# Down and right sweeps of a spatial recurrence: eight products a line instead of nine, with PSUM filled by ScalarE

## The chip, the cores and the metric

One core of a Trainium2 chip runs the whole program as one launch. Its engines work side by side: PE (TensorE, the matrix products, with PEld for its weight loads), DVE (VectorE), ACT (ScalarE), POOL (GpSimd) and SP (SyncE, which here only issues DMAs). The metric is the device time of one execution in microseconds (us); lower is better.

## The reference, cut to what matters

The input is `x`, 4 images of 48 channels, 256 x 256. An attention layer (L0) and a gated feed-forward layer with an 8 x 8 Fourier filter (L3) stand before and after two recurrent layers, L1 and L2, and these two are what the change touches. Each is four sweeps over the image, in which a line depends on the line before it:

```python
def _conv1d(x, w, b):              # x: (batch, channel, position along the line); 5 taps
    y = jax.lax.conv_general_dilated(x, w, window_strides=(1,), padding=[(2, 2)], ...)
    return y + b[None, :, None]

def step(w, b):
    def f(carry, inp):
        nxt = inp + _conv1d(carry, w, b)
        return (nxt, nxt)
    return f
...
_, d_rest = jax.lax.scan(step(down_w, down_b), xs[0], xs[1:])        # down, row by row
...
_, u_rest = jax.lax.scan(step(down_w, down_b), D[Hh - 1], seq)       # up, back over the rows
...
_, r_rest = jax.lax.scan(step(right_w, right_b), ws[0], ws[1:])      # right, column by column
...
_, l_rest = jax.lax.scan(step(left_w, left_b), R[Ww - 1], R[Ww - 2::-1])   # left, back
```

So a line is the input line plus a 5-tap convolution, 48 channels to 48, of the line before. There are 256 lines in down and in right, 255 in up and in left. Between layers the image is normalised in groups and the residual is added.

## The kernel before

**A line on the chip.** Two neighbouring positions stand under each other, so that 48 channels take 96 partitions (`C2`) and a line of one image 128 columns (`PAIRS`); 4 images make 512 columns. The 5 taps become three products with shifted columns (`k` = 0, 1, 2), with weights 96 x 96. For accuracy both the line and the weights are split into a rounded part and a remainder, `high` and `low` (F32R), and a product is made of three: weights high by line high, weights low by line high, weights high by line low. That is 3 x 3 = 9 matmuls for a half line of 256 columns (`Chain.conv`, L273). A line is cut into two half lines, the two *chains* c = 0, 1 (images 0 and 1, images 2 and 3), so that PE can work on one chain while DVE finishes the other: 18 matmuls a line. The bias rides on an extra partition of ones.

**Down, up and right.** The nine matmuls of a half line fill a PSUM tile (`sum`, four of them in turn). Then `Chain.add` on DVE adds the input line twice: L320 writes the rounded sum (`high`), L321 the full sum (`lines`, or `state` in up), and L324 makes one quarter of the remainder `low`. POOL makes the other three quarters of `low` (`Chain.take_rest`, L331), in one instruction of 96x128 and one of 96x256 a line. PE waits for `rounded` ahead of a half line and for `rest` (and `half_rest`) ahead of its last three matmuls.

**Left** is done otherwise already (`Chain.filled_back`): ACT copies the input line into PSUM ahead (`fill`, L637), the matmuls accumulate onto it, DVE makes `high` (L338) and `low` (L340) straight from PSUM (`Chain.split`), and ACT copies the full line out (`keep_state`, L644). POOL adds the line to the residual image (L730), DVE measures statistics of it (L136). In layer 2 ACT also repacks the image for the last phase (L655).

**Blocks.** Input lines come in blocks of 16 (`BLK`): `wide[k]`, two buffers, is loaded by SP. In down a block is 3072 packets of 1 KB (two DMAs of 1536 KB: partitions 0 to 47, then 48 to 95) and ACT normalises it in place (L443, four instructions of 96x2048). In right a block is two DMAs of 2048 and 1024 KB in 32 KB pieces. Finished lines of a block go out in one DMA of 3072 KB. In up, ACT puts the finished line into the output image (L436).

**Order.** All is written by hand: each engine runs its own program, semaphores join them, and each engine, and SP's queue, works strictly in its written order. `norm_phase` comes ahead of each layer; it turns the statistics into `scale` and `shift` and splits the weights (L185, L187).

Of the kernel before, what the change touches and what calls it, by code (L numbers as in the profile page):

```python
# [78 lines left out]
LOWER = slice(0, 32)  # L79

# [15 lines left out]
def row_parts(name, t, hb, tile):  # L96
# [10 lines left out]
    return [(block[part], v[part]) for part in (UPPER, LOWER)]  # L107

# [30 lines left out]

def norm_phase(nc, stats, group_avg, scale, shift, taps=()):  # L140


    with Phase(nc, "gn") as ph:
# [11 lines left out]
        raw = [ph.sb(f"taps{k}", [C2 + 1, 3, C2]) for k in range(len(taps))]  # L155
# [3 lines left out]
        @block.sync  # L159
        def _(sp):  # L160
            for (dram, _, _), tile in zip(taps, raw):
                sp.dma_start(tile[:, :, :], dram).then_inc(taps_in, 16)

        @block.vector
        def _(dve):
# [16 lines left out]
            if taps:  # L182
                dve.wait_ge(taps_in, 16 * len(taps))
            for k, (_, high, low) in enumerate(taps):
                nc.vector.tensor_copy(high[:, :, :], raw[k][:, :, :]).then_inc(split, 1)  # L185
                dve.wait_ge(split, k + 1)
                nc.vector.tensor_tensor(low[:, :, :], raw[k][:, :, :], high[:, :, :], ALU.subtract)  # L187

        @block.tensor
        def _(pe):  # L190
            pe.wait_ge(vec, 5)
            nc.tensor.matmul(pm[0:C2, 0:B], group_avg[:, :], mv[:, :, 0], start=True, stop=True).then_inc(summed, 1)
            pe.wait_ge(vec, 9)
            nc.tensor.matmul(pv[0:C2, 0:B], group_avg[:, :], spread[:, :], start=True, stop=True).then_inc(summed, 1)

        @block.scalar
        def _(act):
            act.wait_ge(summed, 2)
            nc.scalar.activation(std[:, :], pv[0:C2, 0:B], ACT.Sqrt, bias=eps[:, :]).then_inc(rooted, 1)
# [11 lines left out]
STEPS = 2 * H - 1  # L211


class Chain:
# [6 lines left out]
    def __init__(self, nc, ph):  # L221
        self.nc, self.ph = nc, ph
        self.high = ph.sb("high", [C2 + 1, RING, B, PITCH], F32R)
        self.low = ph.sb("low", [C2 + 1, RING, B, PITCH], F32R)
        self.sums = [ph.ps(f"sum{k}", (128, 1024)) for k in range(DEPTH)]
        self.cleared, self.flagged = ph.sem("cleared"), ph.sem("flagged")
# [3 lines left out]
        self.stepped = [ph.sem(f"stepped{c}") for c in range(CHAINS)]  # L230
        self.rest = [ph.sem(f"rest{c}") for c in range(CHAINS)]
        self.half_rest = ph.sem("half_rest")

    def line(self, t):

        return self.sums[t % DEPTH][0:C2, ROW // 2:ROW // 2 + ROW]

    def half_line(self, t, c):
        return self.sums[t % DEPTH][0:C2, ROW // 2 * (1 + c):ROW // 2 * (2 + c)]

    def high_of(self, t, b0, nb):
        return self.high[0:C2, t % RING, b0:b0 + nb, 1:1 + PAIRS]

    def low_of(self, t, b0, nb):
        return self.low[0:C2, t % RING, b0:b0 + nb, 1:1 + PAIRS]

    def clear(self, pool):
        g = self.nc.gpsimd
        g.memset(self.low[:, :, :, :].bitcast(F32), 0.0).then_inc(self.cleared, 1)
        g.memset(self.high[0:C2, :, :, :].bitcast(F32), 0.0).then_inc(self.cleared, 1)  # L250
        pool.wait_ge(self.cleared, 2)
        g.memset(self.high[C2:C2 + 1, :, :, :].bitcast(F32), 1.0).then_inc(self.cleared, 1)
        pool.wait_ge(self.cleared, 3)

        g.memset(self.high[C2:C2 + 1, RING - 1, :, :].bitcast(F32), 0.0).then_inc(self.cleared, 1)
        for c in range(CHAINS):
            pool.wait_ge(self.conved[c], 1)
        g.memset(self.high[C2:C2 + 1, RING - 1, :, :].bitcast(F32), 1.0).then_inc(self.flagged, 1)

    def conv(self, pe, t, r, c, taps, filled=False, first=False, after_plain=True):  # L260

        w_high, w_low = taps
        if not first:
            pe.wait_ge(self.rounded[c], t)
        n = 0
        for w, x in ((w_high, self.high), (w_low, self.high), (w_high, self.low)):
            if x is self.low and not first:
                pe.wait_ge(self.rest[c], t)
                if c == 0 and after_plain:
                    pe.wait_ge(self.half_rest, t)  # L270
            for k in range(3):
                kk = C2 + 1 if k == 1 else C2
                mm = self.nc.tensor.matmul(self.half_line(r, c), w[0:kk, k, :],  # L273
                                           x[0:kk, (r - 1) % RING, 2 * c:2 * c + 2, k:k + PAIRS],
                                           start=(n == 0 and not filled), stop=(n == 8),
                                           skip_group_check=filled)
                n += 1
        mm.then_inc(self.conved[c], 1)

    def plain_there(self, pe, taps):  # L280
        pe.wait_ge(self.cleared, 4)
        for r in range(BLK):
            if r == RING:
                pe.wait_ge(self.flagged, 1)
# [1935 lines left out]
```

## Time and profile before

| what | value |
|---|---|
| median of 3 runs | 9964.6 us (9959.47 to 9966.01) |
| the profiled execution: time | 9973.78 us |
| the profiled execution: span | 9972.0 us |
| busy share of the span | PE 93%, DVE 76%, POOL 48%, ACT 33% |
| mean granted TensorE clock | 0.962 |

The eight sweeps fill the span from 2265 to 7068 us but for about 90 us. The busy share of PE is that of pipelined matmuls: one matmul shows some 285 ns, but in the sweeps a new one starts about every 121 ns, so that the time of a stretch divided by its number of matmuls says more than the busy time.

### The profile page before, as it was taken

To read this page: it belongs to the slowest core of one execution; us is meant where nothing else is said; L and a number is where in the kernel's file an instruction comes from. 1 tells how busy PE (TensorE), PEld (TensorE's weight loads), DVE (VectorE), ACT (ScalarE), POOL (GpSimd) and SP (SyncE) were. 2 spreads that over 40 slices of the span, in tenths; PEclk is the share of its full clock that TensorE was granted. 3 is DMA by queue.
4 is the path that set the end of the run, shared out by engine and by line. 5 is a ranking of instruction groups with operands and counts; after the bars stand their busy time and mean duration, and the time that the engine had idled before them with its cause. 6 is when DMAs were issued, how large, how long until landed. Compare 5 with 4: busy or idle time off the path is not lost. (4 is left out here: it accounts for less than half of the span.)

```text
span 9972.0 us, 200872 instructions
## 1 busy us (share of the span) xinstructions
PE 9323.6 (93%) x67960; PEld 8668.0 (87%) x67960; DVE 7562.5 (76%) x17507; ACT 3296.0 (33%) x3571; POOL 4806.1 (48%) x4443
## 2 busy tenths in 40 slices
PE   6999789998999899997999989988599999999989
PEld 5999756668999899997999989988599999999954
DVE  7778256556888688997888868877688888889844
ACT  2233155541235400442225510277433333333300
POOL 3555134434555455775555545656355455545500
PEclk9999699998999999998999999999799999999999
DMA  6553068787855555686865555499688888878889
GB/s 202 167 170 122 9 171 204 191 188 140 179 137 177 164 177 177 205 273 149 177 146 170 178 168 178 163 284 287 154 129 132 131 132 131 134 125 135 130 272 361
DMA packets 1187610, 1725.21 MB, mean 173 GB/s; under 512 B 833082, under 2 KB 1080192, under 8 KB 1109632
## 3 DMA queue, kind: packets, MB, share of 16 engines
q1 hardware_dynamic: 1187040, 1718.09, 68.2%
q8 instruction: 299, 4.90, 0.2%
q14 instruction: 271, 2.22, 0.1%
HBM read 845.92 MB, written 578.81 MB: 143 GB/s over the span
## 5 line engine op out<-in xcount | busy, mean ns | idle before, releaser
L273 PE MATMUL du_sum<-du_high,sw_down_high 96*96 96x256 f32 x6132 | 1082.4, 285 | 70.4 <-DVE du_high L320 43.2
L273 PE MATMUL du_sum<-du_low,sw_down_high 96*96 96x256 f32 x6132 | 1116.8, 291 | 0.2
L273 PE MATMUL du_sum<-du_high,sw_down_low 96*96 96x256 f32 x6132 | 1075.0, 284 | 1.8 <-issue 1.8
L730 POOL TENSOR_TENSOR rl_wide<-rl_wide,rl_state 96x512 f32<-96x512 f32 x510 | 843.1, 1653 | 391.7 <-ACT rl_state L644 391.7
L1813 PE MATMUL gf_four<-gf_full_high,l_w_hid_full_high 128*128 128x256 f32 x3072 | 884.4, 288 | 52.0 <-DMA gf_left<-gf_full_high 45.8
L273 PEld LDWEIGHTS du_sum<-du_high,sw_down_high 96*96 96x96 f32 x6132 | 828.8, 164 | 79.1 <-DVE du_high L320 45.0
L968 POOL TENSOR_TENSOR gf_full_low<-gf_sums,gf_full_high 96x2080 fp32r<-96x2080 f32 x128 | 595.9, 4656 | 614.0 <-DVE gf_hid_a L1897 609.0
L331 POOL TENSOR_TENSOR du_low<-du_lines,du_high 96x128 fp32r<-96x128 f32 (+1 forms) x1024 | 614.7, 600 | 570.1 <-DVE du_lines L321 570.1
L1813 PE MATMUL gf_four<-gf_full_low,l_w_hid_full_high 128*128 128x256 f32 x3072 | 869.7, 283 | 4.7 <-DMA gf_left<-gf_full_low 4.7
L1813 PE MATMUL gf_four<-gf_full_high,l_w_hid_full_low 128*128 128x256 f32 x3072 | 873.3, 284 | 0.0
L331 POOL TENSOR_TENSOR rl_low<-rl_lines,rl_high 96x128 fp32r<-96x128 f32 (+1 forms) x1024 | 614.1, 600 | 535.4 <-DVE rl_lines L321 535.4
L1813 PE MATMUL gf_four<-gf_left,l_w_hid_left_twice 128*128 128x256 f32 x3072 | 871.0, 284 | 0.0
L1813 PE MATMUL gf_four<-gf_left,l_w_hid_left_low 128*128 128x256 f32 x3072 | 869.6, 283 | 0.0
L331 POOL TENSOR_TENSOR du_low<-du_state,du_high 96x128 fp32r<-96x128 f32 x1020 | 613.2, 601 | 521.9 <-DVE du_state L321 521.9
L962 POOL TENSOR_TENSOR gf_sums<-gf_block 96x520 f32<-96x520 f32 x512 | 602.0, 1205 | 524.9 <-DVE gf_hid_a L1897 517.3
L273 PEld LDWEIGHTS du_sum<-du_high,sw_down_low 96*96 96x96 f32 x6132 | 829.1, 164 | 2.0 <-issue 2.0
L273 PEld LDWEIGHTS du_sum<-du_low,sw_down_high 96*96 96x96 f32 x6132 | 793.5, 163 | 32.3 <-issue 1.1
L436 ACT COPY du_wide<-du_state 96x512 f32<-96x512 f32 x510 | 626.5, 1228 | 507.3 <-DVE du_state L321 507.3
L1279 POOL TENSOR_TENSOR co_low<-co_raw,co_high 128x2880 fp32r<-128x2880 f32 x64 | 508.4, 7943 | 523.5 <-ACT co_high L1271 523.5
L637 ACT COPY rl_sum<-rl_lines 96x512 f32<-96x512 f32 x510 | 325.7, 639 | 1195.9 <-DVE rl_lines L321 1195.9
L1297 PE MATMUL co_x_rest<-co_high,co_pair 128*96 128x432 f32 x2048 | 709.8, 360 | 0.0
L968 POOL TENSOR_TENSOR va_full_low<-va_block,va_full_high 96x1300 fp32r<-96x1300 f32 x128 | 383.7, 3013 | 561.1 <-ACT va_full_high L918 561.1
(230 smaller groups left out, 25463.5 us busy)
## 6 DMA issues: line engine op xcount, KB each, us to landing
co_raw<-in_x_chunks SPq DMA_DIRECT2D x64, 1728.0 KB, 7.0
du_wide<-x SPq DMA_DIRECT2D x64, 1536.0 KB, 20.7
up<-du_wide SPq DMA_DIRECT2D x128, 768.0 KB, 12.4
down<-du_lines SPq DMA_DIRECT2D x28, 3072.0 KB, 27.5
right<-rl_lines SPq DMA_DIRECT2D x28, 3072.0 KB, 19.5
rl_wide<-up SPq DMA_DIRECT2D x32, 2048.0 KB, 8.5
rl_wide<-x SPq DMA_DIRECT2D x32, 2048.0 KB, 16.2
x<-rl_wide SPq DMA_DIRECT2D x32, 2048.0 KB, 10.9
```

The source lines that it names most:

```text
L273: mm = self.nc.tensor.matmul(self.half_line(r, c), w[0:kk, k, :], x[0:kk, (r - 1) % RING, 2 * c:2 * c + 2, k:k + PAIRS], start=(n == 0 and ...
L331: self.nc.gpsimd.tensor_tensor(self.low_of(r, 2 * c, nb), state[:, 0:nb], self.high_of(r, 2 * c, nb), ALU.subtract)\
L436: nc.scalar.copy(result(k, r), by_sub_block(state[:, (TURN + r) % DEPTH])).then_inc(placed, 1)
L637: nc.scalar.copy(ch.line(t), lines[n % 2][:, at].rearrange("p b n -> p (b n)")).then_inc(ch.filled, 1)
L730: nc.gpsimd.tensor_tensor(at, at, by_sub_block(row), ALU.add).then_inc(placed, 1)
L962: last = g.tensor_tensor(self.sums4[:, 4 * t:4 * t + 4, :], d[x], d[y], op)
L968: g.tensor_tensor(self.full["low"][u % self.slots][0:C2, :, :], rows, self.full["high"][u % self.slots][0:C2, :, :], ALU.subtract).then_in ...
L1279: nc.gpsimd.tensor_tensor(low[n % SPLITS][:, :, :], raw[n % RAW_TILES][:, 1:NR, :], high[n % SPLITS][:, 1:NR, :], ALU.subtract)\
L1297: nc.tensor.matmul(s[0:C2, 0:REACH * (hi - lo)], w, high[:, y:y + REACH, lo:hi], start=begin and at == a, stop=end and at == a + 1)
L1813: mm = nc.tensor.matmul(four[tile][t // 2][:, (t % 2) * HN:(t % 2 + 1) * HN], w[0:k, t, 128 * tile:128 * tile + 128], px[0:k, 4 * t + 2 * ...
```

## The change

- A tile's unused partitions are put to work. `high` gets 128 partitions: 96 as before and partitions 64 to 95 once more in partitions 96 to 127 (`TWICE`, `AGAIN`). To this end the weights produce 128 output rows, PSUM is filled with 128 rows, and each input block is loaded with 32 rows twice (`rows_again`, `cols_again`: one more DMA a block).
- The weights that meet `high` carry the high part in rows 0 to 95 and, for the doubled rows, the low part in rows 96 to 127. What is left of weights low by line high are rows 0 to 63 of three taps. The first two taps are done in one product from a new tile `pair`: rows 0 to 63 of `high` and, in partitions 64 to 127, the same rows one column on. The third stays a product with 64 rows. So a half line of down and right has 3 + 1 + 3 + 1 = 8 matmuls instead of 9; up and left keep 9.
- In all four sweeps ACT now fills PSUM with the input line (`fill`, 3 lines ahead, in left 2) and copies the full line out (`keep`). DVE only makes `high` and `low` (`split_line`). `add`, `take_rest` and POOL's share of `low` are gone.
- In down and right ACT makes the lower half of `pair` (`own_rows`), POOL the upper (`shifted_rows`), for each half line.
- In down, POOL normalises the next block in 16 pieces of 128x512, spread over the first 12 lines of a block, one or two a line (`PIECES_AT`); ACT does this only for the first block. `wide` has three buffers in down. `norm_phase` loads and splits more weights.

The core of the diff (the last two pieces are the loops of SP and of POOL in down):

```diff
+def rows_again(t, hb, tile):
+    v = tile.rearrange("p (k s) -> p k s", s=B * SUB)
+    return t[:, :, :, hb, 1].rearrange("w h c s -> c (w h) s")[TWICE.start - C:TWICE.stop - C], v[AGAIN]
...
+    def conv_wide(self, pe, t, r, c, taps, first=False):
+        if not first:
+            pe.wait_ge(self.rounded[c], t)
+        for k in range(3):
+            self.product(r, c, taps.on_high[:, k, :], self.high, FULL, k)
+        self.product(r, c, taps.third[:, taps.third.shape[1] - 1, :], self.high, PAIRED, 2)
+        if not first:
+            pe.wait_ge(self.rest[c], t)
+        for k in range(3):
+            self.product(r, c, taps.on_low[:, k, :], self.low, C2 + 1, k)
+        if not first:
+            pe.wait_ge(self.beside[c], t)
+            pe.wait_ge(self.shifted[c], t)
+        self.product(r, c, taps.pair[:, :], self.pair, FULL, 0, last=True).then_inc(self.conved[c], 1)
...
-    def add(self, dve, t, r, c, row_in, row_out, view):
-        dve.wait_ge(self.conved[c], t + 1)
-        total = view(self.half_line(r, c).rearrange("p (b n) -> p b n", b=2))
-        self.nc.vector.tensor_tensor(view(self.high_of(r, 2 * c, 2)), total, row_in, ALU.add).then_inc(self.rounded[c], 1)
-        self.nc.vector.tensor_tensor(view(row_out), total, row_in, ALU.add).then_inc(self.stepped[c], 1)
...
+    def fill(self, act, t, r, n, line_view, row):
+        if not isinstance(t, int) or t >= DEPTH:
+            act.wait_ge(self.copied, t - DEPTH + 1)
+        self.nc.scalar.copy(line_view(self.line(r, n)), row).then_inc(self.filled, 1)
+
+    def keep(self, act, t, r, n, line_view, row):
+        for c in range(CHAINS):
+            act.wait_ge(self.rest[c], t + 1)
+        self.nc.scalar.copy(row, line_view(self.line(r, n))).then_inc(self.copied, 1)
...
+    def own_rows(self, act, t, r, c):
+        b = slice(2 * c, 2 * c + 2)
+        act.wait_ge(self.rounded[c], t + 1)
+        self.nc.scalar.copy(self.pair[0:PAIRED, 0, b, 1:1 + PAIRS], self.high[0:PAIRED, r % RING, b, 1:1 + PAIRS])\
+            .then_inc(self.beside[c], 1)
+
+    def shifted_rows(self, pool, t, r):
+        for c in range(CHAINS):
+            b = slice(2 * c, 2 * c + 2)
+            pool.wait_ge(self.rounded[c], t + 1)
+            self.nc.gpsimd.tensor_copy(self.pair[PAIRED:FULL, 0, b, 0:PAIRS], self.high[0:PAIRED, r % RING, b, 1:1 + PAIRS])\
+                .then_inc(self.shifted[c], 1)
...
+            for n in range(NB):
+                if n + WIDES < NB:
+                    sp.wait_ge(ch.filled, BLK * n + BLK)
+                    load(n + WIDES)
+                if n < LAST:
+                    sp.wait_ge(ch.copied, BLK * n + BLK)
+                    store(n)
...
+            for t in range(TURN):
+                n, r = t // BLK, t % BLK
+                ch.shifted_rows(pool, t, t)
+                if n + 1 < NB and r < NORM_STEPS:
+                    pool.wait_ge(ch.shifted[1], t + 1)
+                    for piece in PIECES_AT[r]:
+                        norm(n + 1, piece)
+                    pool.wait_ge(normed, BLK * n + PIECES_AT[r][-1] + 1)
```

`norm` waits for `loaded` of the block ahead of its piece 0. The instructions move as follows.

PE, the first lines of down in layer 1; `sum0` and `sum1` are the PSUM tiles of two lines. Before, one line of two half lines and the start of the next:

```order
L273 MATMUL du16098_sum0<-du16098_high,sw16023_down_high 96x256 x3
L273 MATMUL du16098_sum0<-du16098_high,sw16023_down_low 96x256 x3
L273 MATMUL du16098_sum0<-du16098_low,sw16023_down_high 96x256 x3
L273 MATMUL du16098_sum0<-du16098_high,sw16023_down_high 96x256 x3
L273 MATMUL du16098_sum0<-du16098_high,sw16023_down_low 96x256 x3
L273 MATMUL du16098_sum0<-du16098_low,sw16023_down_high 96x256 x3
```

The same line in the change:

```order
L320 MATMUL du16121_sum0<-du16121_high,dn16024_down_on_high 128x256 x3
L320 MATMUL du16121_sum0<-du16121_high,dn16024_down_third 128x256
L320 MATMUL du16121_sum0<-du16121_low,dn16024_down_on_low 128x256 x3
L320 MATMUL du16121_sum0<-du16121_pair,dn16024_down_pair 128x256
L320 MATMUL du16121_sum0<-du16121_high,dn16024_down_on_high 128x256 x3
L320 MATMUL du16121_sum0<-du16121_high,dn16024_down_third 128x256
L320 MATMUL du16121_sum0<-du16121_low,dn16024_down_on_low 128x256 x3
L320 MATMUL du16121_sum0<-du16121_pair,dn16024_down_pair 128x256
```

A line has 16 matmuls where it had 18, and the last one of a half line reads `pair`, which ACT and POOL write.

POOL, the start of down in layer 1 in the change (before, two subtractions L331 of 96x128 and 96x256 stood here for each line):

```order
L410 COPY du16121_pair<-du16121_high 64x2x128 x2
L595 ISA
L595 TENSOR_SCALAR du16121_wide1<-du16121_wide1,all49_scale,all49_shift 128x8x64
L410 COPY du16121_pair<-du16121_high 64x2x128 x2
L595 TENSOR_SCALAR du16121_wide1<-du16121_wide1,all49_scale,all49_shift 128x8x64
L410 COPY du16121_pair<-du16121_high 64x2x128 x2
L595 TENSOR_SCALAR du16121_wide1<-du16121_wide1,all49_scale,all49_shift 128x8x64 x2
```

The copies of line 0 come first; then piece 0 of the next block, which waits for that block's load, stands ahead of the copies of line 1.

ACT, the start of right in layer 1 in the change (before, ACT had nothing there until the turn to left, where L637 and L644 took turns):

```order
L379 COPY rl24996_sum2<-rl24996_wide0 128x512
L402 COPY rl24996_pair<-rl24996_high 64x2x128
L379 COPY rl24996_sum3<-rl24996_wide0 128x512
L402 COPY rl24996_pair<-rl24996_high 64x2x128
L385 COPY rl24996_lines0<-rl24996_sum0 96x512
L402 COPY rl24996_pair<-rl24996_high 64x2x128
L379 COPY rl24996_sum0<-rl24996_wide0 128x512
```

Four ACT instructions now stand in every line of down and right, two of which PE waits for within the line.

## Rows read from the trace of the kernel before

**Rows 1.** The page: the span.

```profile
span 9972.0 us, 200872 instructions
```

**Rows 2.** Windows: us; busy (count) of PE, PEld, DVE, ACT, POOL; clock; DMA; GB/s.

```profile
2265.00:2865.00 600.00, 577.04 (x4626) 567.35 (x4626) 458.72 (x1280) 130.46 (x66) 307.88 (x513) 0.97 0.76 157
...
3454.00:4032.00 578.00, 571.16 (x4610) 562.22 (x4610) 457.91 (x1279) 1.37 (x3) 306.72 (x512) 0.99 0.50 173
...
6390.00:7068.00 678.00, 601.65 (x4588) 595.31 (x4586) 537.88 (x1258) 513.81 (x742) 422.16 (x256) 0.92 0.86 267
```

**Rows 3.** Windows within layer 1's down, up, right and left.

```profile
2600.00:2840.00 240.00, 240.00 (x1952) 236.28 (x1950) 194.10 (x542) 56.45 (x28) 130.22 (x217) 1.00 0.77 170
2900.00:3400.00 500.00, 499.95 (x4054) 490.37 (x4053) 402.46 (x1126) 276.12 (x225) 270.69 (x450) 1.00 0.55 175
3500.00:3900.00 400.00, 400.00 (x3252) 393.79 (x3251) 323.40 (x903) 0.00 (x0) 216.38 (x362) 1.00 0.51 180
4100.00:4500.00 400.00, 400.00 (x3295) 400.00 (x3294) 387.46 (x915) 196.18 (x366) 302.41 (x184) 1.00 0.81 273
```

**Rows 4.** Timeline of right: start, us, engine, line, instruction [idle before <-releaser].

```profile
3700.18 0.53 PE L273 MATMUL rl_sum<-rl_low,sw_right_high 96*96 96x256 f32 x3
...
3700.74 0.42 DVE L320 TENSOR_TENSOR rl_high<-rl_sum,rl_wide 96x256 fp32r<-96x256 f32 x1 [0.34 <-PE rl_sum L273]
```

**Rows 5.** Timeline of DVE in left, layer 1.

```profile
4202.19 0.42 DVE L338 CAST rl_high<-rl_sum 96x256 fp32r<-96x256 f32 x1
4202.65 0.42 DVE L340 TENSOR_TENSOR rl_low<-rl_sum,rl_high 96x256 fp32r<-96x256 f32 x1
```

**Rows 6.** ACT's groups of instructions: line, tiles, shape, count, busy us, mean ns, idle.

```profile
L637 ACT COPY rl_sum<-rl_lines 96x512 f32<-96x512 f32 x510 | 325.7, 639 | 1195.9 <-DVE rl_lines L321 1195.9
L644 ACT COPY rl_state<-rl_sum 96x512 f32<-96x512 f32 x510 | 296.7, 582 | 349.6 <-DVE rl_low L340 274.6 <-issue 68.7
...
L888 ACT COPY gf_block<-gf_block 96x130 f32<-96x130 f32 x60 | 16.8, 279 | 0.0
...
L436 ACT COPY du_wide<-du_state 96x512 f32<-96x512 f32 x510 | 626.5, 1228 | 507.3 <-DVE du_state L321 507.3
```

**Rows 7.** Timeline of ACT in left, layer 2, where it has no wait.

```profile
6802.35 0.69 ACT L637 COPY rl_sum<-rl_lines 96x512 f32<-96x512 f32 x1
6802.98 0.58 ACT L644 COPY rl_state<-rl_sum 96x512 f32<-96x512 f32 x1
6803.46 1.13 ACT L655 COPY rl_px<-rl_wide 96x512 f32<-96x512 f32 x1
```

**Rows 8.** Windows: first half of a block's load, its second half, a store.

```profile
2584.00:2592.00 8.00, 8.00 (x67) 7.89 (x66) 6.40 (x18) 0.00 (x0) 4.28 (x7) 1.00 1.14 129
2593.00:2600.00 7.00, 7.00 (x59) 6.91 (x58) 5.52 (x16) 0.00 (x0) 3.76 (x7) 1.00 1.15 218
2529.50:2536.60 7.10, 7.10 (x60) 6.98 (x59) 5.84 (x17) 5.57 (x3) 3.74 (x7) 1.00 1.11 448
```

**Rows 9.** POOL's groups of instructions, shapes kept apart.

```profile
L730 POOL TENSOR_TENSOR rl_wide<-rl_wide,rl_state 96x512 f32<-96x512 f32 x510 | 843.1, 1653 | 391.7 <-ACT rl_state L644 391.7
L962 POOL TENSOR_TENSOR gf_sums<-gf_block 96x520 f32<-96x520 f32 x512 | 602.0, 1205 | 524.9 <-DVE gf_hid_a L1897 517.3 <-ACT gf_block L890 7.4 <-POOL gf_full_low L968 0.2
...
L331 POOL TENSOR_TENSOR rl_low<-rl_lines,rl_high 96x256 fp32r<-96x256 f32 x512 | 349.8, 683 | 310.1 <-DVE rl_lines L321 310.1
...
L258 POOL MEMSET du_high<- 1x520 f32 x2 | 1.1, 526 | 8.7 <-PE du_sum L273 8.7
...
L936 POOL MEMSET gf_zero<- 96x130 f32 x1 | 0.2, 209 | 86.6 <-POOLq L56 86.6
```

**Rows 10.** Timeline of layer 1's start, and of the turn from down to up.

```profile
2258.89 0.46 DVE L187 TENSOR_TENSOR sw_down_low<-gn_taps,sw_down_high 97x288 fp32r<-97x288 f32 x1
...
2261.47 19.70 SPq L379 DMA_DIRECT2D du_wide<-x  x4
...
2865.31 0.42 DVE L320 TENSOR_TENSOR du_high<-du_sum,du_lines 96x256 fp32r<-96x256 f32 x1 [1.85 <-ACTq L434]
```

More of the change, by code:

```diff
@@ L248, in clear @@
         g = self.nc.gpsimd
[L249 to L255, printed above, removed]
+        g.memset(self.pair[:, :, :, :].bitcast(F32), 0.0)
@@ L263, in conv, with product @@
+    def product(self, r, c, w, x, rows, at, last=False):
+        return self.nc.tensor.matmul(self.half_line(r, c, w.shape[-1]), w[0:rows], x[0:rows, (r - 1) % x.shape[1], 2 * c:2 * c + 2, at:at + PAIRS],
+                                     start=False, stop=last, skip_group_check=True)
+    def conv_wide(self, pe, t, r, c, taps, first=False):
         if not first:
             pe.wait_ge(self.rounded[c], t)
[L265 to L270, printed above, removed]
-            for k in range(3):
[L272 to L277, printed above, removed]
@@ new lines, in fill_back @@
+            def fill_back(i, k, r, first=False, last=False):
+                if first and k == 0:
+                    act.wait_ge(ch.copied, H)
+                if r == BLK - 1 and not (first and k == 0) and not (last and k == 1):
+                    act.wait_ge(back_in[k], 48 * i + 48 * k)
+                if last and k == 1 and r == BLK - 1:
+                    row = last_line
+                elif r == BLK - 1:
+                    row = lines[k][:, BLK - 1]
+                else:
+                    row = lines[1 - k][:, BLK - 2 - r]
+                ch.fill(act, TURN + BLK * (2 * i + k) + r, TURN + r, FULL, by_column, row[:, :, :])
@@ L438, in _ @@
[L438 to L444 removed]
+                            act.wait_ge(ch.copied, H)
@@ new lines, in back @@
+                            for ahead in range(1, AHEAD_THERE):
+                                fill_back(0, 0, ahead, first)
+                            nc.scalar.copy(last_line[:, :, :], lines[1][:, BLK - 1]).then_inc(turned, 1)
+                            nc.scalar.copy(result(0, 0), by_sub_block(lines[1][0:C2, BLK - 1])).then_inc(turned, 1)
+                            act.wait_ge(turned, 2)
+                        at = BLK * k + r + AHEAD_THERE
+                        over = at >= 2 * BLK
@@ new lines, in keep_there, with there @@
+            def keep_there(i, k, r, first=False):
+                if r == 0 and not first:
+                    act.wait_ge(stored[k], 16 * i)
+                ch.keep(act, BLK * (2 * i + k) + r, r, C2, by_column, lines[k][:, r])
+            def there(i, first=False, last=False):
+                for k in range(2):
+                    for r in range(BLK):
+                        at, t = BLK * k + r + AHEAD_THERE, BLK * (2 * i + k) + r
+                        ends = last and k == 1 and r == BLK - 1
+                        if not ends:
+                            ch.own_rows(act, t, r, 0)
+                        if not (last and at >= 2 * BLK):
+                            fill_there(0 if first and at < 2 * BLK else i + at // (2 * BLK), at // BLK % 2, at % BLK)
+                        if not ends:
+                            ch.own_rows(act, t, r, 1)
+                        keep_there(i, k, r, first)
```

479 lines of the change are left out of this document (247 added, 232 removed).

## The prediction

> **What bounds the kernel now.** The span is 9972.0 us [rows 1]; the sum below is made against the profiled time of 9973.8 us, 9.2 us above the median of 9964.6, and the forecast is given at the median. I read first the stretches in which the change works. In right, 400 us hold 3252 matmuls, so a line of 18 takes 400 x 18 / 3252 = 2.214 us; in down it is 240 x 18 / 1952 = 2.213, in up 2.220, in left 2.185 [rows 3]. PE is busy all the time there and the granted clock is 1.00, the upper level of 2.4 GHz. Left is the clean case: 2.185 / 18 = 0.1214 us a matmul with nothing between. Down, up and right lose 0.03 us a line on top of it. So PE's count of matmuls sets the pace in all sweeps but left of layer 2, which takes 678 us at a clock of 0.92 [rows 2] for reasons that the change doesn't touch.
>
> Next I asked what stands close behind PE. In right the DMA engines are busy 0.50 of the time, in down 0.76 at less throughput (157 against 173 GB/s) [rows 2]: the 1 KB packets of down's loads are slow. The first half of a block's load moves 129 GB/s, the second 218, a store 448, all with the engines full [rows 8]. So down has a second bound close by, right has not.
>
> **The change, part by part.**
>
> *Right.* 16 matmuls at 0.1214 are 1.942 us a line. I take 1.95, if nothing else is late. DVE: L338 and L340 start 0.46 apart and the second takes 0.42 [rows 5]: 0.88 us a half line, 1.76 a line, below 1.95. The loop from matmul to matmul: DVE begins 0.56 us after the first of the last three matmuls [rows 4], which is 0.56 - 2 x 0.121 = 0.32 after the last one began; with L338's 0.42 the rounded line is there at 0.74. PE has by then the other chain's eight matmuls to do, until 9 x 0.121 = 1.09. `low` is ready at 0.32 + 0.46 + 0.42 = 1.20 and is wanted after four products, at 1.57. `pair` is wanted at 1.09 + 7 x 0.121 = 1.94, so ACT and POOL have 1.94 - 0.74 = 1.2 us for their copies. All of it is early.
>
> ACT is new in this loop: `fill` as L637, 0.64 us, `keep` as L644, 0.58, and two `own_rows` of 64x256. No such copy is in the trace; it lies between 0.28 (L888, 130 columns) and 0.58 (512 columns) [rows 6], about 0.38 on the line between them. Together 0.64 + 0.58 + 0.76 = 1.98 us, more than 1.95. But where ACT never waits, its instructions overlap: L637 shows 0.69 and the next starts after 0.63, L644 shows 0.58 and the next starts after 0.48 [rows 7]. With 0.06 to 0.1 off each, four instructions take about 1.65 us, at the upper end (0.58 for a copy, no overlap) 2.38. I take 1.65: hidden behind PE.
>
> So right gains 256 x (2.214 - 1.95) = 68 us a layer. Against it stands a longer start: line 0 waits for a third DMA of 1 MB and for ACT's first fill, some 5 us. Net 63, in two layers **126 us**. The 7 MB that a block now moves in 16 x 1.95 = 31 us are 226 GB/s, while left moves 273 [rows 3]: hidden.
>
> *Up* keeps 18 matmuls and loses what made it slower than left. DVE has four operations a line instead of five, and POOL's part goes. ACT's `fill` 0.64 and `keep` into the image, L436's 1.23 [rows 6], are 1.87, below 2.19. A line of 2.19 gives 255 x 0.03 = 8 us, less some 2 at the turn, where `fill` must wait for the last `keep`; that turn shows a wait of 1.85 already [rows 10]. In two layers **12 us**. If ACT's two copies were not to overlap, it would still be nothing lost.
>
> *Down* has the same PE saving, 256 x 0.26 = 67 us, but two things grow there.
>
> First, DMA. A load of 3.15 MB takes 1.57 / 0.129 + 1.57 / 0.218 = 12.2 + 7.2 = 19.4 us; the rows loaded twice add 1.05 MB of the same packets: 4.8 us at 218 GB/s, 8.1 us at 129. With a store of 3.15 / 0.448 = 7.0 us [rows 8] a block needs 31.2 to 34.5 us of full DMA engines; PE needs 16 x 1.95 = 31.2. Both rates are rates of this very load; I take the slow one, since the added DMA reaches only 32 partitions, the narrowest of the three. The fast end would come from its source, the rows that the second half has just read.
>
> The Trainium skill bears on this: "SBUF — State Buffer", section "Door 1: The DMA port swizzle", says that partitions 64 to 127 lie on 8 of the 16 ports that DMA uses, as 0 to 63 do, so that a transfer into 96 to 127 has half of them. By it the first half of the load (partitions 0 to 47, 8 ports) is slow and the second (48 to 95, 12 ports) faster, as the row shows; the added DMA has 8, and the slow rate holds. By the fast rate the sum would be 2 x 56 us lower.
>
> Second, POOL. It now copies two half lines of 64x256 a line and, in 12 of 16 lines, normalises 16 pieces of 128x512 (scale and shift from memory). Neither is in the trace. Below, a memset of 520 columns takes 0.53 and of 130 0.21 [rows 9]: 0.31 for 256 columns, 0.52 for 512. Above, an operation with two sources takes 0.68 for 256 columns and 1.65 for 512 (L730; L962, without its strides, 1.21 for 520) [rows 9]. These have one source: half of L962's growth over L331, (1.205 - 0.683) / 264 = 2.0 ns a column, is 1.0 ns, with some 0.17 fixed. That gives 0.43 for a copy and, at 0.70, a piece. With 24 waits on its own results at 0.06 each (twice the 0.03 between the last matmul's end and DVE's start [rows 4]), the 12 lines cost 24 x 0.43 + 16 x 0.70 + 1.4 = 22.9 us, below PE's 12 x 1.95 = 23.4: just hidden. At the upper end it is 24 x 0.68 + 16 x 1.65 + 1.4 = 44.1 us, and a copy queued behind a piece holds PE's eighth product.
>
> Down then goes by its loads. They start at 2261.5 [rows 10]; a load takes 19.4 + 8.1 = 27.5 us. POOL meets the wait for block 1 ahead of line 1's copies, so line 2 starts when two loads are in, at 2316.5. Then 15 blocks at 34.5 and one at PE's 31.2 end at 2865, where down ends now (2865.3) [rows 10]. The gain of PE is eaten whole: **0**. At the fast end (24.2 us a load, blocks at 31.2) it ends at 2309.9 + 499 = 2809, 56 earlier. PE's waits of some 3 us a block may lower its clock for a while, as the 0.92 of layer 2's left [rows 2] has it; while the loads set the pace, slower matmuls only shorten the next wait.
>
> *Left* keeps its instructions: 0. *norm_phase* has eight small loads instead of three and some ten more DVE operations of 0.3 to 0.5 us (L187: 0.46) [rows 10]: 5 us a layer, **-10**.
>
> Sum: 126 + 12 + 0 - 10 = **128 us**; 9973.8 becomes 9846, at the median **9837 us**.
>
> **The rivals.**
>
> *Down gains too.* The doubled rows come at the fast rate and POOL is as cheap as taken: 2 x 56 more, about 9725; with some POOL lateness 9745. For it: those rows were just read. Against it: every other narrow 1 KB transfer here is slow.
>
> *ACT becomes the bound* in right. If its four instructions do not overlap, because each starts with a semaphore, a line takes 1.98 plus four gaps of 0.03, 2.1 us: right gains 256 x 0.11 - 5 = 24 a layer instead of 63, and the time is 9837 + 78 = 9915. Rows 7 speak against it.
>
> *POOL becomes the bound of down*: the other side. At two-source prices a block takes 44.1 + 4 x 1.95 = 51.9 us, down ends at 2316.5 + 15 x 51.9 + 31.2 = 3126, 261 us later: 9837 + 522 = 10359. It decides where down loses the 64 us a layer that the rest gains, 64 / 15 = 4.3 us a block, at 38.8 us: with a copy at 0.5, a piece of 1.08 us. The Trainium skill's "GPSIMD Engine Reference", section "Engine selection", calls GpSimd's one-input operations roughly line-rate and its two-input ones about half as fast as VectorE's, which speaks against this rival; L331 of this trace (0.68 against DVE's 0.42 for the same columns) agrees with the second half; the first no row here shows.
>
> **How the numbers follow.** Chances: the forecast 0.48, down gains too 0.25, ACT 0.13, POOL 0.14. The range 9730 to 9950 leaves out the dear end of POOL (0.11) and the far half of the cheap case. A measurement tells apart about 0.2%, 20 us: faster than 9945 with 0.84, within 0.04, slower than 9985 with 0.12.
>
> **What would show it.** Right, 578 us now [rows 2], should come down to about 515, PE busy throughout, matmuls 0.121 apart, clock 1.00. Up should show left's 2.19 a line. Down should show DMA engines near full, waits of some 3 us once in a block, and about the same 600 us. Wrong it is if right keeps a line above 2.05 (look at what `pair` waits for), if pieces on POOL show over 1 us, or if the third DMA of a load runs at over 200 GB/s.

## The result, and the profile after

The changed kernel takes 13872.3 us (median of 4 runs, 13863.6 to 13886.5) where the kernel before took 9964.9 in the same comparison (4 runs): ratio 1.3925, 95% interval 1.3908 to 1.3941. It is slower by 39%, where the prediction had 1% less.

The page of the changed kernel: the span, and TensorE's granted clock in 40 slices of 347 us.

```profile
span 13884.7 us, 205088 instructions
...
PEclk9996997555555555589555555555569799999999
```

The slices at 5 are down, up and right of the two layers. The windows below answer [rows 2, 3]; columns as there. The first four lie within down, up, right and left of layer 1, the other three are the whole of down and right of layer 1 and of left of layer 2.

```profile
2400.00:2800.00 400.00, 400.00 (x1393) 322.02 (x1392) 146.85 (x348) 163.43 (x348) 136.90 (x264) 0.50 0.44 92
3600.00:4600.00 1000.00, 1000.00 (x3582) 821.61 (x3582) 336.67 (x796) 334.27 (x398) 0.00 (x0) 0.50 0.35 92
4900.00:5900.00 1000.00, 1000.00 (x3479) 804.94 (x3479) 368.10 (x870) 407.77 (x870) 173.16 (x435) 0.50 0.33 97
6000.00:6500.00 500.00, 500.00 (x4137) 500.00 (x4136) 478.45 (x1136) 246.38 (x460) 381.45 (x230) 1.00 0.77 258
2300.00:3480.00 1180.00, 1173.64 (x4083) 944.71 (x4083) 431.02 (x1020) 478.61 (x1018) 386.33 (x751) 0.50 0.43 89
...
4808.00:5981.00 1173.00, 1173.00 (x4082) 944.34 (x4082) 431.57 (x1020) 477.16 (x1018) 203.49 (x511) 0.50 0.33 98
10304.00:10976.00 672.00, 598.29 (x4583) 592.13 (x4582) 535.21 (x1253) 514.05 (x741) 420.28 (x254) 0.92 0.84 265
```

Right takes 1000 x 16 / 3479 = 4.60 us a line (before 2.21), down 400 x 16 / 1393 = 4.59, up 1000 x 18 / 3582 = 5.03; left is about what it was, 500 x 18 / 4137 = 2.18, and 672 us in layer 2 (before 678). Counted from its second line, a down of 574 us and a right of 567 have become 1180 and 1173. PE is busy all the time in each of them: no other engine keeps it waiting. But the clock is 0.50, the lower level of 1.2 GHz, in down, up and right, and 1.00 in left. The weight loads (PEld) are busy only 80 to 82% of the time, in left all of it.

A line of right, on PE and then on PEld (the changed kernel's timeline), shows that the clock is only a part of it:

```profile
5300.36 0.84 PE L320 MATMUL rl_sum<-rl_high,sw_right_on_high 128*128 128x256 f32 x3
5301.13 0.58 PE L320 MATMUL rl_sum<-rl_high,sw_right_third 64*128 64x256 f32 x1
5301.64 1.01 PE L320 MATMUL rl_sum<-rl_low,sw_right_on_low 97*128 97x256 f32 x3
5302.44 0.41 PE L320 MATMUL rl_sum<-rl_pair,sw_right_pair 128*128 128x256 f32 x1
5302.66 0.84 PE L320 MATMUL rl_sum<-rl_high,sw_right_on_high 128*128 128x256 f32 x3
```

```profile
5301.13 0.28 PEld L320 LDWEIGHTS rl_sum<-rl_high,sw_right_third 64*128 64x128 f32 x1 [0.22 <-issue]
5301.64 0.71 PEld L320 LDWEIGHTS rl_sum<-rl_low,sw_right_on_low 97*128 97x128 f32 x3 [0.22 <-issue]
5302.23 0.33 PEld L320 LDWEIGHTS rl_sum<-rl_pair,sw_right_pair 128*128 128x128 f32 x1
```

`pair` begins 0.22 before the next `on_high`: that is a matmul's step at this clock, 0.213 in the mean. From `on_high` to `third` it is 0.77 for three, 0.13 too much, from `third` to `on_low` 0.51 for one, 0.30 too much, and from `on_low` to `pair` 0.80 for three, 0.16 too much. PEld is idle for 0.22 ahead of `third` and of `on_low`, and waits for nothing ("issue"). From 97 to 128 rows, at `pair`, it has no such pause. So PE runs dry where it goes from 128 rows to the one product with 64, and where it comes back. This way there and back is called an *excursion* below. A half line takes 2.30 us where 8 x 0.213 would be 1.70: an excursion costs 0.59 us at the lower clock.

What the prediction had feared of ACT and POOL does not show here, where PE needs 4.6 us a line: their new instructions take about what it had taken for them (E1 and E7 show what POOL does at the upper clock). The changed kernel's groups (mean ns as the last number before the second bar):

```profile
L402 ACT CAST rl_pair<-rl_high 64x256 fp32r<-64x256 f32 x1020 | 412.9, 405 | 1361.1 <-DVE rl_high L394 1328.7 <-issue 32.2
L410 POOL CAST du_pair<-du_high 64x256 fp32r<-64x256 f32 x1020 | 403.9, 396 | 1522.1 <-DVE du_high L394 1521.7
L595 POOL TENSOR_SCALAR du_wide<-du_wide,all_scale,all_shift 128x512 f32<-128x512 f32 x480 | 367.8, 771 | 56.7 <-DMA du_wide<-x 20.2
```

### The profile page after: what moved, and what is told of

The parts are those of the page before. It is cut to its first block and busy times, and to the rows that moved or that the text cites. A ratio compares the mean times of both kernels' runs of the same rounds, so it can differ in the third digit from the quotient of the medians.

```text
span 13884.7 us, 205088 instructions
## 1 busy us (share of the span) xinstructions
PE 13182.1 (95%) x65944; PEld 11210.7 (81%) x65944; DVE 7413.5 (53%) x16007; ACT 5203.2 (37%) x8049; POOL 4147.0 (30%) x3899
## 5 line engine op out<-in xcount | busy, mean ns | idle before, releaser
L394 DVE CAST du_high<-du_sum 128x256 fp32r<-128x256 f32 x2044 | 868.5, 425 | 3214.9 <-PE du_sum L320 3214.9
L320 PE MATMUL du_sum<-du_low,dn_down_on_low 97*128 97x256 f32 x6132 | 2058.5, 470 | 0.0
L320 PEld LDWEIGHTS du_sum<-du_low,dn_down_on_low 97*128 97x128 f32 x6132 | 1457.2, 317 | 458.2 <-issue 458.2
L320 PE MATMUL du_sum<-du_high,dn_down_on_high 128*128 128x256 f32 x6132 | 1721.0, 415 | 65.8 <-ACT du_sum L379 65.8
L320 PE MATMUL du_sum<-du_high,dn_down_third 64*128 64x256 f32 x4084 | 1620.0, 497 | 0.0
L320 PEld LDWEIGHTS du_sum<-du_high,dn_down_on_high 128*128 128x128 f32 x6132 | 1546.4, 330 | 67.0 <-ACT du_sum L379 61.6
L320 PEld LDWEIGHTS du_sum<-du_high,dn_down_third 64*128 64x128 f32 x4084 | 1018.6, 308 | 458.2 <-issue 458.2
L320 PE MATMUL rl_sum<-rl_low,sw_right_on_low 97*128 97x256 f32 x3072 | 1031.7, 470 | 0.0
L396 DVE TENSOR_TENSOR rl_low<-rl_sum,rl_high 96x256 fp32r<-96x256 f32 x2044 | 860.7, 421 | 70.2
L320 PE MATMUL rl_sum<-rl_high,sw_right_on_high 128*128 128x256 f32 x3072 | 862.2, 415 | 27.2 <-ACT rl_sum L379 27.2
```

Of the source, the lines that this page charges most:

```text
L320: return self.nc.tensor.matmul(self.half_line(r, c, w.shape[-1]), w[0:rows], x[0:rows, (r - 1) % x.shape[1], 2 * c:2 * c + 2, at:at + PAIR ...
L394: self.nc.vector.tensor_copy(high[0:n], total).then_inc(self.rounded[c], 1)
L396: self.nc.vector.tensor_tensor(low[0:C2], total[0:C2], high[0:C2], ALU.subtract).then_inc(self.rest[c], 1)
```

## The experiments

Theory: the products with 64 rows among products with 97 and 128 are the cause, by the pause of each excursion and by the clock that goes with it. Rivals: a product of the new form is dear by its size or operands, not by the change of rows; and the low clock has its own cause, so that only the pauses are the change's.

**E1: the third product padded to 128 rows.**

```diff
-        self.third = ph.sb(f"{name}_third", [PAIRED, thirds, n], F32R) if wide else None
+        self.third = ph.sb(f"{name}_third", [FULL, thirds, n], F32R) if wide else None
...
+                    nc.vector.memset(t.third[PAIRED:FULL, :, :].bitcast(F32), 0.0)
...
-        self.product(r, c, taps.third[:, taps.third.shape[1] - 1, :], self.high, PAIRED, 2)
+        self.product(r, c, taps.third[:, taps.third.shape[1] - 1, :], self.high, FULL, 2)
```

> The changed kernel, but every product with the weights `third` runs over 128 rows, of which rows 64 to 127 meet weights of zero: same result, same number of matmuls, no matmul of 64 rows. Theory A (a matmul of 64 rows among matmuls of 97 and 128 makes PE run dry at each change, 0.59 us a half line, and with these gaps the clock stays at its lower level): no gaps, clock 0.96, about 9840 us, 9730 to 9950, right's line at 1.95 us. Theory B (PE waits for the copies into `pair`, or other waits within a half line): 13870 us, lines of 4.60 us. Theory C (128 output columns, accumulated onto PSUM that ACT filled, run slowly): 13870 us. Theory D (the gaps are small, the sweeps only never leave the low clock in which they start): 9840 us too.

Measured: 9824.7 us (4 runs) against 9963.7, ratio 0.9862, interval 0.9846 to 0.9879. Down, up and right of layer 1, and right of layer 2 (windows of E1):

```profile
2300.00:2829.00 529.00, 506.88 (x4050) 493.99 (x4051) 427.99 (x1012) 455.50 (x1009) 381.08 (x748) 0.99 0.94 195
2900.00:3380.00 480.00, 480.00 (x3997) 480.00 (x3996) 375.31 (x888) 388.74 (x444) 0.00 (x0) 1.00 0.68 200
3430.00:3921.00 491.00, 491.00 (x4057) 490.47 (x4056) 428.80 (x1014) 456.52 (x1012) 200.88 (x507) 1.00 0.70 227
...
5692.00:6244.00 552.00, 507.58 (x4080) 504.89 (x4079) 430.84 (x1019) 456.67 (x1017) 202.52 (x511) 0.96 0.64 204
```

Multiplying 64 rows of zeros more takes away 4048 us. At the upper clock right has 491 x 16 / 4057 = 1.936 us a line at 1.00, up 480 x 18 / 3997 = 2.162. So the 64-row product is the cause of the loss, by its pauses, the clock or both, and the rest of the change gains 1.4%.

**E2: one 64-row matmul of nine in a half line of left, in the kernel before.**

```diff
-                kk = C2 + 1 if k == 1 else C2
+                kk = C2 + 1 if k == 1 else 64 if filled and w is w_low and k == 0 else C2
```

> The kernel before, in which one of the nine matmuls of a half line of left (weights low, first tap) runs over 64 rows instead of 96; 32 rows of a remainder product are left out. No `pair`, 96 output columns. Left starts at the upper clock, straight from right. Theory A: the clock falls in left, a half line takes 9 x 0.213 + 0.59, a line 5.03 us as in the changed kernel's up; left of layer 1 goes from 558 to about 1280 us, the whole to about 11300 us. Theory D: the clock stays at 1.00, a line takes about 2.8 us, the whole about 10200 us. Theories B and C: left as it was, 9965 us.

Measured: 10182.2 us (one run; 32 rows of one product are left out). A window in left of layer 1, E2:

```profile
4100.00:4500.00 400.00, 400.00 (x2541) 316.94 (x2540) 314.12 (x705) 150.97 (x282) 228.53 (x142) 1.00 0.67 210
```

The line takes 400 x 18 / 2541 = 2.83 us instead of 2.185 [rows 3], 0.32 us an excursion, PEld falls to 79%, and the clock stays at 1.00. So the pause belongs to the change of rows: here there is no `pair`, and the outputs have 96 columns. Two excursions a line do not bring the clock down here.

**E3: the 64-row products of both half lines side by side** (one excursion a line instead of two; the third product is last in chain 0 and first in chain 1, in up too).

```diff
+        if c == 1:
+            third(False)
         for k in range(3):
             self.product(r, c, taps.on_high[:, k, :], self.high, FULL, k)
...
+        if c == 0:
+            mm = third(True)
```

> The changed kernel with its 64-row matmuls moved: last in a half line of chain 0, first in one of chain 1, in down, up and right, so that a line goes to 64 rows and back once instead of twice. Same products. Theory A: half of the gaps, 0.59 us less a line in 1534 lines, 12960 us if the clock stays low; about 10200 us if so few gaps let it rise. Theories B and C: 13870 us.

Measured: 11363.1 us (one run). Windows of E3 in down and in up, and its turn from down to up:

```profile
2400.00:2880.00 480.00, 478.70 (x3210) 413.75 (x3209) 339.31 (x803) 377.58 (x802) 309.41 (x600) 1.00 0.83 181
3000.00:4000.00 1000.00, 1000.00 (x4063) 898.98 (x4062) 381.05 (x902) 381.80 (x452) 0.00 (x0) 0.50 0.37 99
```

```profile
2915.20 0.28 PE L320 MATMUL du_sum<-du_pair,dn_down_pair 128*128 128x256 f32 x1
2917.87 1.00 PE L320 MATMUL du_sum<-du_high,dn_down_on_high 128*128 128x256 f32 x3 [2.39 <-ACT du_sum L391]
...
2919.45 1.65 PE L320 MATMUL du_sum<-du_high,dn_down_third 64*128 64x256 f32 x6
```

Most lines of down and right take 2.32 us (the mean of the first window, 2.39, has POOL's lines of two pieces in it): 16 x 0.1214 and 0.38, one excursion, though it holds two 64-row matmuls. In up an excursion holds six and costs 4.43 - 18 x 0.213 = 0.59 at the lower clock, as it does with one in the changed kernel. It is the change of rows that costs, not the product. But up fell to 0.50 where down had 1.00, and the rows show where: at the turn's pause of 2.4 us, after which it did not come back in up. Up, too, has one excursion a line, so their number alone does not decide whether the clock rises.

**E4: one 64-row matmul in a block** of 16 lines, else E1.

```diff
-        ... self.high, FULL, 2)
+        ... self.high, PAIRED if c == 0 and r % BLK == 8 else FULL, 2)
```

> As the kernel with 128 rows for `third`, but in one half line of each block of 16 lines (chain 0, line 8) of down and right the product runs over 64 rows again: 64 such matmuls in all. Theory A: each shows a gap of some 0.15 to 0.3 us at the upper clock, which does not fall; the whole within 20 us of the kernel without them. It shows what the change of rows costs by itself.

Measured: 9847.3 us (one run), clock 1.00 in right. The half line of E4 with the excursion:

```profile
3449.74 0.53 PE L321 MATMUL rl_sum<-rl_high,sw_right_on_high 128*128 128x256 f32 x3
3450.20 0.38 PE L321 MATMUL rl_sum<-rl_high,sw_right_third 64*128 64x256 f32 x1
...
3451.09 0.53 PE L321 MATMUL rl_sum<-rl_high,sw_right_on_high 128*128 128x256 f32 x3
```

It takes 1.35 us instead of 8 x 0.1214 = 0.97: 0.38 us for a lone excursion, more than the 0.15 to 0.3 expected. With 64 of them, 24 us, the kernel is 23 us above E1.

**E5: 64 rows only from block 4 on**, in down and right of E1.

```diff
-        with pe.Fori(1, NB) as i:
+        for blocks, rows in (((1, 4), FULL), ((4, NB), PAIRED)):
+            with pe.Fori(*blocks) as i:
...
```

> The padded kernel (E1, 9825 us), but in down and right the third product is padded to 128 rows only in blocks 0 to 3; from block 4 on it has 64 rows again, so the 64-row lines begin while the granted clock is 1.00. Up stays padded. Theory A (the two excursions a line to 64 rows themselves bring the clock down): after block 3 a line takes 4.60 us at a clock of 0.50, in 192 of 256 lines of four sweeps; right of layer 1 495 + 192 x (4.60 - 1.94) = 1006 us, down 540 + 192 x (4.60 - 2.12) = 1016, in all about 9825 + 4 x 495 = 11800 us. Theory D (the change's clock is low only because it was low when down began, and nothing in these lines lowers it): the clock stays 1.00 and a line costs 16 x 0.1214 plus two excursions of 0.326 (E2) to 0.39 (E4) us, 2.59 to 2.72 us; right 620 to 645 us, down 632 to 656, in all 10250 to 10350 us. Which of the two holds is seen at one place: right of layer 1 after its 64th line.

Measured: 10693.5 us (one run), neither of the two numbers. Windows of E5 in right of layer 1, and in right of layer 2 after its 64th line; then PE at that line.

```profile
3700.00:4190.00 490.00, 490.00 (x2901) 393.01 (x2901) 306.68 (x726) 340.56 (x726) 143.62 (x363) 1.00 0.49 158
...
6240.00:7110.00 870.00, 870.00 (x3028) 700.42 (x3027) 320.02 (x757) 351.97 (x754) 149.50 (x378) 0.50 0.32 94
```

```profile
6229.50 0.63 PE L321 MATMUL rl_sum<-rl_low,sw_right_on_low 97*128 97x256 f32 x3
6237.18 0.57 PE L321 MATMUL rl_sum<-rl_pair,sw_right_pair 128*128 128x256 f32 x1 [7.05 <-ACT rl_pair L404]
```

Right of layer 1 took 490 x 16 / 2901 = 2.70 us a line at 1.00 to its end (642 us in all), and both downs 663 and 666 us. Theory A as written falls: these lines do not lower the clock. Yet right of layer 2 took 870 x 16 / 3028 = 4.60 us a line at 0.50, from a pause of 7 us on. That gave a third theory, P: a pause lowers the clock, and lines with 64 rows never bring it back.

**E8: a pause made in down, and the pause of right taken away** (E5 with ACT's loop of right written out, as in E6).

```diff
...
+                if t == H // 2:
+                    pool.wait_ge(ch.shifted[1], t)
+                    for j in range(12):
+                        nc.gpsimd.memset(last_line[:, :, :], 0.0).then_inc(paused, 1)
+                        pool.wait_ge(paused, j + 1)
                 ch.shifted_rows(pool, t, t)
```

> E5 (10694 us; 64-row products in down and right from block 4 on), with ACT's loop of right written out as in E6, so that right of layer 2 has no pause of 7 us at its 64th line, and with one pause put into down: ahead of the copies of line 128 POOL writes 12 tiles of 128x512 that nobody reads (12 x 0.53 and their waits, some 7 us in which PE runs dry). Theory P (in E5 the lines with 64 rows held the clock at 1.00 as long as PE ran on; a pause brings it to 0.50, and these lines never bring it back): down has 2.70 us a line up to line 128 and 4.60 after it, 147 + 173 + 7 + 127 x 4.60 = 911 us instead of 663; right of layer 2 has no pause, keeps 1.00 and takes 642 us instead of 1010; in all 10694 + 2 x 248 - 368 = 10820 us. Rival L (the clock fell in layer 2's right for another reason than PE's pause): down keeps 2.70 us a line after its pause, 670 us, and right of layer 2 stays at 1010: 10710 us, or 10340 if the jump back itself was that reason.

Measured: 10814.2 us (one run), theory P's number. Windows of E8 in down ahead of the pause and after it, and in right of layer 2; then PE at the pause.

```profile
2460.00:2600.00 140.00, 140.00 (x831) 112.29 (x830) 87.52 (x207) 97.53 (x207) 81.53 (x156) 1.00 0.78 170
2625.00:3190.00 565.00, 565.00 (x1967) 455.09 (x1967) 207.15 (x491) 230.97 (x491) 181.41 (x356) 0.50 0.35 77
6720.00:7220.00 500.00, 500.00 (x2961) 401.09 (x2960) 312.88 (x741) 347.62 (x740) 147.21 (x370) 1.00 0.49 159
```

```profile
2618.84 0.58 PE L321 MATMUL du_sum<-du_pair,dn_down_pair 128*128 128x256 f32 x1 [4.51 <-POOL du_pair L412]
```

The same line takes 2.70 us ahead of one pause of 4.5 us and 4.60 for all of the 127 lines after it, in both layers (908 us a down); right of layer 2, now without a pause, takes 642 us at 1.00.

**E9: up, too, with 64 rows from block 4 on** (6 of 18 matmuls; E8 without the pause).

```diff
...
-                self.product(r, c, w[:, k, :], self.high, w.shape[0], k)
+                self.product(r, c, w[:, k, :], self.high, rows if w is taps.third else w.shape[0], k)
```

> E8 without the pause, and in up the three products of the third tile have 64 rows from block 4 on (6 of 18 matmuls of a line, as in the changed kernel; blocks 0 to 3 padded). Theory P: the clock is 1.00 when the 64-row lines of up begin, and stays: a line takes 2.163 + 2 x 0.385 = 2.93 us (0.385 us an excursion as in E5), up 551 + 191 x 0.77 = 698 us, in all 10694 - 368 + 2 x 147 = 10620 us. Rival A (with a third of the matmuls at 64 rows the lines lower the clock by themselves, as up of the changed kernel and of E3 could be read): 5.03 us a line, up 1100 us, 11420 us in all.

Measured: 10641.8 us (one run), near theory P's 10620; a window of E9 in up:

```profile
3110.00:3660.00 550.00, 550.00 (x3350) 447.49 (x3350) 314.68 (x745) 323.73 (x370) 0.00 (x0) 1.00 0.51 142
```

550 x 18 / 3350 = 2.955 us a line at 1.00, against 5.03 in the changed kernel, at 0.50: the same instructions.

**E6: E1 with ACT's loop of right written out, and the pieces of down over 13 lines.** It is the answer to E1's right of layer 2 (552 us against 495 in layer 1), where ACT pauses five times, and to E1's POOL.

```diff
-            there(0, first=True)
-            with act.Fori(1, NB // 2 - 1) as i:
-                there(i)
-            there(NB // 2 - 1, last=True)
+            for i in range(NB // 2):
+                there(i, first=(i == 0), last=(i == NB // 2 - 1))
...
-NORM_STEPS = 12
+NORM_STEPS = 13
```

> E1 with two edits. ACT's loop of right is written out (no jump back), and the 16 pieces of a block in down are spread over 13 lines instead of 12. If the pauses of about 10 us in right of layer 2, one every 32 lines and each beginning with ACT idle ahead of a copy for 8.8 to 9.9 us while its code is fetched by the instruction queue, come from the jump back, right of layer 2 falls from 553 to about 500 us (its line from a mean of 2.167 to 1.95); if ACT's code is fetched late in straight lines too, it stays near 553. In down three lines of a block instead of four take two pieces: 0.54 us less a block, 9 us a layer, if POOL sets the pace there; nothing if the loads do. Together about 9825 - 53 - 18 = 9754 us against 9825 (E1) and 9965 (before); by the other theory 9805 to 9825.

ACT at one of E1's pauses:

```profile
5816.76 0.58 ACT L386 COPY rl_lines<-rl_sum 96x512 f32<-96x512 f32 x1
5826.70 0.41 ACT L403 CAST rl_pair<-rl_high 64x256 fp32r<-64x256 f32 x1 [9.36 <-issue]
5827.01 0.58 ACT L380 COPY rl_sum<-rl_wide 128x512 f32<-128x512 f32 x1
5827.53 0.40 ACT L403 CAST rl_pair<-rl_high 64x256 fp32r<-64x256 f32 x1
5827.84 0.57 ACT L386 COPY rl_lines<-rl_sum 96x512 f32<-96x512 f32 x1
5828.31 0.40 ACT L403 CAST rl_pair<-rl_high 64x256 fp32r<-64x256 f32 x1
```

Measured: 9768.2 us (4 runs) against 9969.2, ratio 0.9803, interval 0.9786 to 0.9819. Right of layer 2 in E6:

```profile
5692.00:6187.00 495.00, 494.86 (x4076) 494.30 (x4076) 430.61 (x1020) 452.05 (x1017) 202.25 (x511) 1.00 0.71 226
```

The pauses came from the jump back; without it right takes 495 us in both layers. Down gave 7 us a layer, where 9 were expected from POOL's price.

**E7: 12 of 16 pieces**, one a line, else E6. A quarter of each block is left out: it stays unnormalised.

```diff
-PIECES_AT = [range(BLK * r // NORM_STEPS, BLK * (r + 1) // NORM_STEPS) for r in range(NORM_STEPS)]
+PIECES_AT = [range(r, r + 1) for r in range(NORM_STEPS)]
...
```

> E6, but POOL normalises only 12 of the 16 pieces of a block in down, one a line (a quarter of the block stays unnormalised). If POOL's lines of two pieces (2.48 us against 1.93) are what holds down at 2.116 us a line in E1, all lines take 1.93 to 1.95 and down falls to 500 to 510 us: two layers together some 45 us below E6. If the loads set the pace (33.1 us a block in E1), down stays at 530 to 540 us and the lines wait at the head of a block instead.

Measured: 9721.8 us (one run); down 508 and 511 us where E6 had 533: POOL's lines of two pieces (2.48 us against 1.93) held it, not the loads.

**E10: ACT takes the other four pieces**, else E7, and nothing is left out.

```diff
...
+                if t // BLK + 1 < NB and t % BLK in (2, 5, 8, 11):
+                    norm_share(t // BLK + 1, t % BLK // 3)
```

> E6 (9768 us) with POOL and ACT sharing the normalisation in down: POOL takes 12 of a block's 16 pieces, one a line, ACT the other four (image 3, in lines 2, 5, 8 and 11, after its own copies of the line). Nothing is left out. If POOL's lines of two pieces were what held down (E7, where a quarter was left out, had 508 and 511 us), down takes 508 to 515 us and the whole 9722 to 9735 us: ACT has some 0.3 us a line to spare, and is filled three lines ahead, so a fourth of its lines can take 0.6 us more. If ACT's piece delays its copies into the pair tile, these four lines take 2.2 us instead of 1.94: down 525 us, 9755 us in all.

Measured: 9742.6 us (4 runs) against 9974.1, ratio 0.9772, interval 0.9756 to 0.9788, the fastest kernel here that leaves nothing out. Down took 520 us, between the two numbers: ACT's four lines take 2.15 us.

## Why the prediction was wrong

**The step that failed** is "16 matmuls at 0.1214 are 1.942 us a line". It gave the product with 64 rows the price of its 256 columns, and took PE's clock of 1.00 over from the kernel before. [rows 3] could not show the price, because before the change every matmul of the sweeps has 96 or 97 rows. The step needed bounds, as `own_rows` and POOL's piece had, and a rival by which PE itself becomes dearer; it had none, and the range ended 3900 us short.

A row for such bounds was in the same trace, ahead of the sweeps: in the attention layer the kernel before goes from 96 rows to 48 and on to 86, at a granted clock of 0.50 (PE, then PEld):

```profile
1104.72 0.53 PE L1473 MATMUL qk_pg<-qk_turned,qk_scaled 96*96 96x96 f32 x2
1105.18 0.63 PE L1472 MATMUL qk_pg<-qk_scaled,qk_turned 48*96 48x96 f32 x2
1105.61 0.52 PE L1473 MATMUL qk_pg<-qk_turned,qk_scaled 48*96 48x96 f32 x2
1106.06 3.51 PE L1475 MATMUL qk_pg<-qk_out,qk_minus 86*96 86x96 f32 x20
1105.18 0.39 PEld L1472 LDWEIGHTS qk_pg<-qk_scaled,qk_turned 48*96 48x96 f32 x2 [0.17 <-issue]
```

Two matmuls of 96 rows take 0.32 us there (one every 0.16), but 0.46 and 0.43 pass from start to start where the rows fall to 48, and 0.45 where they rise again: at least 0.14 + 0.11 + 0.13 = 0.38 us an excursion. That is for 48 rows, not 64; taken over as an estimate for 3068 half lines it is 1170 us, which turns the forecast from faster to slower.

The Trainium skill's "TensorEngine Tiling (Array Packing)", section "Tiling Modes", lists tiles of 64 rows as another configuration of the array than 128 rows and says under "Key Properties" that changing the mode drains TensorE. The runs agree, if a product of 64 rows counts as such a mode: PEld is idle at 128 to 64 and 64 to 97, not at 97 to 128, and padding to 128 rows ends it. An excursion there and back costs 0.32 us in E2, 0.38 in E3, E4 and E5, and 0.59 at the lower clock.

**The clock did the larger part.** Down's first line meets a clock of 0.50: it fell at 2239 us, after PE's last matmul of the phase before, and PE has only 12 matmuls from there to 2298; in the kernel before and in E1 the clock is at 1.00 within some 20 us of the first line. In the changed kernel it stayed at 0.50 from 2239 to 5990 us and from 6547 to 10308. In E5, E8 and E9 the lines with two excursions neither lowered the clock nor raised it, and a pause of 4.5 or 7 us lowered it. E3's lines of down and right, with one excursion, did raise it, its lines of up, also with one, did not; what of a line brings the clock back stays open. The sum, as an estimate, per line: excursions 2.70 - 1.94 = 0.76 us in 1024 lines of down and right and 2.955 - 2.162 = 0.79 in 510 of up, 1180 us; clock 4.60 - 2.70 = 1.90 in the first, 5.03 - 2.955 = 2.07 in the second, 3000 us. From E1's 9825 that is 14005; taking off what the longer lines cover, E1's pauses in right of layer 2 (57 us) and in down POOL's lateness and its wait for the second load (89), 13860, where 13872 was measured. Even at 1.00 throughout, the change would have been slower than before, by the same estimate some 9825 + 1180 - 146 = 10860 us.

**The other steps**, read from E1, E6 and E7, where the 64 rows are gone:

- *Right* 1.95 us a line: 1.936. ACT's four instructions start 0.31, 0.52, 0.31 and 0.47 apart, 1.61 us where 1.65 was taken, hidden. The start grew by 9 us where 5 were taken (from up's end to right's second line 34.4 us before, 43.3 in E1), and layer 1 gained 63 in all, as forecast. In layer 2 it gained 6: ACT stood still for 8.3 to 9.4 us at each of five jumps back, and in each of these pauses the trace has a packet of the queue that loads instructions; no step had that.
- *Up* 2.19: 2.162. It gained 13 us a layer where 6 were forecast.
- *Down* 0: counted from its second line it gained 31 to 35 us a layer in E1 and 60 to 66 in E7. The mis-sized term is the doubled rows' rate. Windows of E1 in one load's three DMAs, to be read beside [rows 8]:

```profile
2500.00:2507.00 7.00, 7.00 (x59) 6.95 (x59) 6.04 (x16) 6.49 (x16) 4.31 (x10) 1.00 1.11 125
2508.00:2514.00 6.00, 5.71 (x48) 5.50 (x47) 4.78 (x12) 5.11 (x13) 5.04 (x11) 1.00 1.11 211
2515.00:2520.00 5.00, 4.71 (x39) 4.50 (x39) 3.94 (x10) 4.20 (x10) 4.14 (x9) 1.00 1.11 189
```

  The third DMA moves 189 GB/s, near the second's 211; taken was the first's 129, with the port rule of the Trainium skill's "SBUF — State Buffer" ("Door 1: The DMA port swizzle") behind it. The measurement differs from what I made of that rule. POOL's piece was 0.77 us (taken 0.70) and its copy 0.40 (0.43), so that not the loads but POOL set down's pace, 33.2 us a block.
- *`norm_phase`* 5 us a layer: it did not grow. From left's last matmul in layer 1 to down's first load it takes 35.0 us in the kernel before, 34.0 in the changed one and 34.9 in E1. What grew, from 62 to 75 us, is the way from left's last matmul to down's second line, which the prediction had counted under down: the first load takes 27 us instead of 22, and line 0's products, done during the load before, now wait for `fill`.

The sum of 128 us met E1's 139 by chance: down and up gave more, right of layer 2 less.

## What to carry to other kernels

Count a product by the rows it shares with its neighbours, not by its columns alone: a product of 64 rows between products of 97 or 128 cost 0.38 us on top of its 0.121 at the upper clock here, and padded with zeros nothing on top. A busy PE at a clock of 0.50 is a bound of its own: look for what ended the upper clock (a pause) and whether the work after it can bring it back. An edit that puts a form of instruction into the inner loop that the loop does not have yet gets bounds and a rival, on the bounding engine first; look for the nearest row in the whole trace, not in the loop alone.

## What was not expected of the hardware

- Two lasting paces of one instruction stream: 2.70 and 4.60 us a line in E8, on either side of one pause of 4.5 us. The padded lines of E1 return to 1.00 after a longer pause (windows of E1 after 8.6 us without a matmul):

```profile
5828.00:5836.00 8.00, 7.46 (x50) 7.23 (x49) 4.92 (x12) 5.01 (x13) 2.38 (x6) 0.81 0.80 337
5838.00:5888.00 50.00, 50.00 (x415) 49.98 (x414) 43.64 (x104) 46.80 (x104) 20.30 (x52) 1.00 0.52 168
```

- One and the same loop of ACT jumps back without a pause in layer 1 and with 8 to 9 us in layer 2. Why the code is fetched again in one and not in the other was not tried.
